# The mLSTM mixing stage of a fused block: exponents by matmul, values in four column strips

## Chip, cores and metric

One core of a Trainium2 chip runs the whole program. The metric is device time in microseconds, from launch to the last output.

## What is computed

The program is two layers: cross attention, a mixture of experts, mLSTM mixing, and a gated feed-forward. The change is in the mLSTM mixing, cut here to what it must compute. There are 8 batches of 256 positions, 16 heads of 32 channels; q is the normed residual, k and v are the context; F is the running sum of log forget gates, `a = input gate - F`.

```python
log_D = where(s >= t, F[s] - F[t] + ig[t], -inf)
D = exp(log_D - max_t(log_D))                # = exp(a[t] - M[s]),  M[s] = running max of a
C = (q @ k.T) / sqrt(32) * D
h = C @ v / (max(|C.sum(-1)|, exp(-max_log_D)) + 1e-6)
hn = (h - mean(h)) * rsqrt(var(h) + 1e-6) * ln_scale
x = x + tanh(g_xattn[1]) * hn
```

## The kernel before

`mlstm` runs three parts, each a block of its own with a barrier at its end: `row_stats`, `gates` and `mix`. `gates` makes the gate rows (128 rows, one for each batch and head, 256 positions each) and writes normed queries and context, turned and cut into a high and a low half, to the DRAM tensor `xT`. It stores `-M` as `nm` (L1845) and keeps `a` as columns in `acol` (L1958).

`mix` goes over 8 batches n, and over 16 heads h in each, with two halves (u) of every input buffer. C is held transposed, keys on partitions: 256 columns for the first 128 keys and 128 for the second, as the upper triangle's other block is empty (`SW` = 384).

- SyncE's queue loads, for each batch: queries `qs` and keys `ks` in three parts each (L2049, six transfers of 512 KB with rows of 1 KB, each to 32 partitions); then `-M` spread to all partitions in `D0` (L2055, L2056, 3 MB); then the context `cx` (L2059). It loads batch n when batch n-2 is done.
- GpSimd copies the context into `va`, 33 columns for each head, the 33rd all ones (L2023), and masks the triangle in `D0` (L2030). ScalarE waits for both masks of the batch before its first exponential.
- ScalarE makes D of each head by two exponentials, 256 and 128 columns, with `acol` as bias (L2112, L2113), and one square root for each batch (L2117).
- TensorE works in pairs of heads: `scores` (L2075, two matmuls a head, four PSUM banks) of the next pair, then `values` (L2089 to L2091): three fp32 matmuls a head with 128 columns of C as the weights and 33 columns of `va` moving, so that row sums come out as the 33rd column.
- VectorE multiplies scores by D for each head (L2192), copies the results out (L2129), and between the heads of batch n does the 17 steps of `finish` for batch n-1: divide, mean, variance, root, scale, add to the residual, and the sums `bn_stats` for the next norm.

Of the kernel before, what the change touches and what calls it, by code (L numbers as in the profile page):

```python
# [6 lines left out]
BF16 = mybir.dt.bfloat16  # L7
# [1711 lines left out]
def mlstm(nc, io, X, K, S):  # L1719

    with ExitStack() as outer:
        o = Room(nc, outer, "ml")
        mean = o.sb("mean", [P, NT])
        rstd = o.sb("rstd", [P, NT])
        acol = o.sb("acol", [P, 2, CT, B * NH])
        en = o.sb("en", [P, CT, B * NH])
        row_stats(nc, K, "ml_st", 1e-5, mean, rstd)
        gates(nc, io, X, K, S, mean, rstd, acol, en)  # L1730
        mix(nc, io, X, K, S, acol, en)


def gates(nc, io, X, K, S, mean, rstd, acol, en):
# [3 lines left out]
    with ExitStack() as ctx:  # L1738
# [19 lines left out]
        nM = r.sb("nM", [P, C])  # L1758
        ps_q = r.ps("ps_q", [P, 2, 512])
# [25 lines left out]
        nM_stored = r.sem("nM_stored")  # L1785
# [34 lines left out]
        def _(sp):  # L1820
# [27 lines left out]
            sp.wait_ge(nM_stored, 16)  # L1848

        @block.tensor  # L1850
        def _(pe):
# [32 lines left out]
            for k, src in enumerate((a, mx)):  # L1884
                for ct in range(CT):
                    last = nc.tensor.transpose(ps_b[:, k * C + ct * P:k * C + ct * P + P],
                                               src[:, ct * P:ct * P + P], ident[:])
# [3 lines left out]
        def _(act):  # L1891
# [13 lines left out]
            nc.scalar.activation(en[:], acol[:, 1], ACT.Exp, scale=-1.0)  # L1905

        @block.vector
        def _(dve):
# [45 lines left out]
            c(nc.vector.tensor_tensor(mx[:], Fc[:], M[:], ALU.add))  # L1954
            c(nc.vector.tensor_scalar(nM[:], M[:], -1.0, None, ALU.mult))
            dve.sem_inc(rows_ready, 1)
            dve.wait_ge(cols, 1)
            nc.vector.tensor_copy(acol[:].rearrange("p j c h -> p (j c h)"), ps_b[:]).then_inc(cols_ready, 1)  # L1958


def mix(nc, io, X, K, S, acol, en):

    gate = K["gate"]
    with ExitStack() as ctx:
        r = Room(nc, ctx, "mx")
# [26 lines left out]
        mixed = r.sem("mixed")  # L1992
        h_copied = r.sem("h_copied")
        var_ready = r.sem("var_ready")
        root = r.sem("root")
        df = r.sem("df")
# [15 lines left out]

        @block.gpsimd
        def _(pool):
            nc.gpsimd.memset(va[:], 1.0).then_inc(made, 1)
            pool.wait_ge(made, 1)

            def batch(n, g, u):
                pool.wait_ge(c_in, 16 * n + 16)
                if past(n, 2):  # L2020
                    pool.wait_ge(mixed, NH * n - NH)
                pool.sem_inc(apart, 1)
                nc.gpsimd.tensor_copy(va[:, u, :, :].rearrange("p c (h w) -> p c h w", w=HW)[:, :, :, 0:DH],  # L2023
                                      cx[:].rearrange("p c (h d) -> p c h d", d=DH)).then_inc(va_ready, 1)
# [12 lines left out]
        def _(sp):
            sp.dma_start(lnb[:], row_of(io["l1_ln_scale"])).then_inc(ln_in, 16)
            vc = io["ctx"].rearrange("b (c p) t -> b p c t", p=P)
            rows = S["nm"].rearrange("(b a h) s -> b a (h s)", b=B, a=1)  # L2040

            def batch(n, g, u):
                if past(n, 2):
                    sp.wait_ge(scored, NH * n - NH)
                x = S["xT"][n]
                for k, (q, c) in enumerate(((0, 0), (1, 0), (0, 1))):
                    for j, (dst, part) in enumerate(((qs, q), (ks, c))):
                        v = x[part, HC * j:HC * j + HC].rearrange("c (h d) s -> d (c h) s", d=DH)
                        sp.dma_start(dst[DH * k:DH * k + DH, u, :, :], v).then_inc(q_in[u], 16)  # L2049
                if past(n, 2):  # L2050
                    sp.wait_ge(d_ready, NH * n - NH)
                    sp.sem_inc(apart, 1)

                v = rows[n].broadcast_to([P, NH * C]).rearrange("p (h s) -> p h s", h=NH)
                sp.dma_start(D0[:, u, :, 0:C], v).then_inc(spread[u], 16)  # L2055
                sp.dma_start(D0[:, u, :, C:SW], v[:, :, P:C]).then_inc(spread[u], 16)  # L2056
                if past(n, 1):
                    sp.wait_ge(va_ready, n)
                sp.dma_start(cx[:], vc[n]).then_inc(c_in, 16)  # L2059
# [4 lines left out]
        def _(pe):  # L2064
            def scores(n, g, u, pair):
                if pair == 0:
                    pe.wait_ge(q_in[u], 96 * g + 96)
                heads = (2 * pair, 2 * pair + 1)
                if past(n, 1) or pair >= 2:
                    pe.wait_ge(c_ready, NH * n + 2 * pair - 2)  # L2070
                for h in heads:


                    for lo, t in ((P, P), (0, 0)):
                        last = nc.tensor.matmul(ps_s[:, h % 4, lo:lo + C], ks[:, u, h, t:t + P].bitcast(F32R),  # L2075
                                                qs[:, u, h, :].bitcast(F32R), start=True, stop=True)
                last.then_inc(scored, 2)

            def values(n, g, u, pair):
                if pair == 0:  # L2080
                    pe.wait_ge(va_ready, n + 1)
                if pair % 4 == 0 and past(n, 1):
                    pe.wait_ge(h_copied, 2 * n - 1 + pair // 4)
                for h in (2 * pair, 2 * pair + 1):
                    pe.wait_ge(c_ready, NH * n + h + 1)
                    at = slice((h % 8) * HW, (h % 8) * HW + HW)
                    v = [va[:, u, ct, h * HW:h * HW + HW] for ct in range(CT)]
# [890 lines left out]
```

## Time and profile before

| | |
|---|---|
| time of three runs | 2594.9, 2595.85, 2604.54 us (median 2595.85) |
| the profiled execution, its own time | 2587.33 us, of which the span is 2585.6 |
| TensorE, VectorE, ScalarE, GpSimd busy | 2003.2, 1221.6, 828.6, 1028.0 us |
| `gates` | until 1347 us |
| `mix` | 1347 to 1635 us |
| mean granted TensorE clock | 0.823 |

The clock is given as a share of 2.4 GHz: 1.00 is 2.4 GHz and 0.50 is 1.2 GHz. A matmul's duration runs to the end of its drain, so that durations of matmuls in a row overlap: what one costs is read from start to start. fp32 matmuls are shown as two records each; a matmul in fp32r or bf16 as one.

### The profile page before, as it was taken

To read this page: it belongs to the slowest core of one execution; us is meant where nothing else is said; L and a number is where in the kernel's file an instruction comes from. 1 tells how busy PE (TensorE), PEld (TensorE's weight loads), DVE (VectorE), ACT (ScalarE), POOL (GpSimd) and SP (SyncE) were. 2 spreads that over 40 slices of the span, in tenths; PEclk is the share of its full clock that TensorE was granted. 3 is DMA by queue.
4 is the path that set the end of the run, shared out by engine and by line. 5 is a ranking of instruction groups with operands and counts; after the bars stand their busy time and mean duration, and the time that the engine had idled before them with its cause. 6 is when DMAs were issued, how large, how long until landed. Compare 5 with 4: busy or idle time off the path is not lost. (4 is left out here: it accounts for less than half of the span.)

```text
span 2585.6 us, 32105 instructions
## 1 busy us (share of the span) xinstructions
PE 2003.2 (77%) x8408; PEld 1298.1 (50%) x8408; DVE 1221.6 (47%) x2331; ACT 828.6 (32%) x1522; POOL 1028.0 (40%) x1016
## 2 busy tenths in 40 slices
PE   4859999995430999994565999649999999799960
PEld 2412223231320555552565899648787878645430
DVE  6977888882651111123422777833433333211225
ACT  1116666663000222220013445123333333234314
POOL 2322333332676445544431122254445444334533
PEclk9969999997555999997555555569999999999985
DMA  4453344440115999997679995593101000194549
GB/s 152 162 115 70 89 91 92 91 86 27 34 44 194 284 304 305 309 308 208 186 202 230 232 239 121 177 346 140 50 0 49 0 17 0 39 332 82 94 80 177
DMA packets 287889, 372.19 MB, mean 144 GB/s; under 512 B 40676, under 2 KB 188612, under 8 KB 287812
## 3 DMA queue, kind: packets, MB, share of 16 engines
q1 hardware_dynamic: 240292, 295.38, 40.3%
q0 software_dynamic: 34720, 63.34, 12.0%
q10 hardware_dynamic: 12800, 12.58, 1.4%
q8 instruction: 32, 0.52, 0.1%
q14 instruction: 45, 0.37, 0.1%
HBM read 265.67 MB, written 105.56 MB: 144 GB/s over the span
## 5 line engine op out<-in xcount | busy, mean ns | idle before, releaser
L797 DVE TENSOR_REDUCE sm_negm<-sm_ps_m 128x1 f32<-128x512 f32 x512 | 329.5, 688 | 81.0 <-PE sm_ps_m L692 79.0
L770 ACT ACTIVATE sm_P<-sm_ps_s 128x1024 f32<-128x1024 f32 x256 | 248.3, 1021 | 145.4 <-PE sm_ps_s L701 144.0
L2465 POOL TENSOR_TENSOR dn_wp<-dn_w,dn_wm 128x1024 fp32r<-128x1024 f32 x64 | 154.0, 2407 | 244.4 <-DVE dn_wm L2406 244.4
L692 PE MATMUL sm_ps_m<-sm_K,sm_Q 105*128 105x512 bf16 x512 | 182.7, 400 | 39.9 <-DMA sm_K<-scr_mk 22.5
L2350 PE MATMUL dn_ps_g<-dn_dT,dn_wp 128*128 128x512 f32 x768 | 186.8, 392 | 28.1 <-POOL dn_wp L2465 27.9
L2336 PE MATMUL dn_ps_o<-dn_wdp,dn_hp 128*128 128x512 f32 x768 | 184.9, 390 | 5.8 <-DVE dn_hp L2426 5.8
L2420 DVE TENSOR_TENSOR dn_h<-dn_g,dn_ps_u 128x512 f32<-128x512 f32 x64 | 44.0, 688 | 305.3 <-ACT dn_g L2382 305.3
L2350 PE MATMUL dn_ps_u<-dn_dT,dn_wp 128*128 128x512 f32 x768 | 184.5, 389 | 0.0
L1580 PE MATMUL m0e_ps_g<-m0e_wgu,m0e_xeT 128*128 128x384 f32 x512 | 176.6, 488 | 0.0
L2350 PEld LDWEIGHTS dn_ps_g<-dn_dT,dn_wp 128*128 128x128 f32 x768 | 145.2, 190 | 59.8 <-issue 27.8
L2336 PEld LDWEIGHTS dn_ps_o<-dn_wdp,dn_hp 128*128 128x128 f32 x768 | 143.8, 188 | 37.1 <-issue 6.9
L701 PE MATMUL sm_ps_s<-sm_Q,sm_K 108*128 108x512 bf16 x512 | 154.5, 384 | 7.1 <-DMA sm_Q<-scr_mx 6.5
L2350 PEld LDWEIGHTS dn_ps_u<-dn_dT,dn_wp 128*128 128x128 f32 x768 | 144.1, 188 | 30.0
L1511 POOL DMA_INDIRECT scr_y<-m0e_oe,m0e_idx x64 | 101.3, 1582 | 132.9 <-DVE m0e_oe L1656 72.4
L932 POOL DMA_INDIRECT scr_table<-r_pair,r_rowi x128 | 127.2, 994 | 57.8 <-issue 38.9
L1647 DVE SCALAR_TENSOR_TENSOR m0e_h<-m0e_ps_g,m0e_tab,m0e_sg 128x192 f32<-128x192 f32 x64 | 26.8, 418 | 250.8 <-ACT m0e_sg L1625 250.8
L2648 PE MATMUL f1e_ps_g<-f1e_wgu,f1e_xeT 128*128 x312 | 143.1, 602 | 1.3 <-SPq L2608 1.3
L713 PE MATMUL sm_ps_o<-sm_P,sm_Vg 128*32 128x512 f32 x1024 | 137.0, 607 | 0.7 <-ACT sm_P L770 0.7
L692 PEld LDWEIGHTS sm_ps_m<-sm_K,sm_Q 105*128 105x128 bf16 x512 | 49.4, 98 | 171.3 <-DVE sm_negm L797 78.0
L2192 DVE SCALAR_TENSOR_TENSOR mx_C<-mx_ps_s,mx_D 128x384 f32<-128x384 f32 x128 | 69.8, 551 | 107.8 <-ACT mx_D L2113 59.3
L1599 PE MATMUL m0e_ps_d<-m0e_wdn,m0e_hT 96*128 96x512 f32 x256 | 120.3, 593 | 0.0
L1580 PEld LDWEIGHTS m0e_ps_g<-m0e_wgu,m0e_xeT 128*128 128x128 f32 x512 | 93.5, 193 | 51.9 <-issue 1.1
(342 smaller groups left out, 3789.2 us busy)
## 6 DMA issues: line engine op xcount, KB each, us to landing
m0e_wgu<-in_L_ffn_wg SPq DMA_DIRECT2D x64, 384.0 KB, 6.6
m0e_wgu<-in_L_ffn_wu SPq DMA_DIRECT2D x64, 384.0 KB, 7.8
m0e_wdn<-in_L_ffn_wd SPq DMA_DIRECT2D x64, 384.0 KB, 6.3
mx_D<-scr_nm SPq DMA_DIRECT2D x8, 2048.0 KB, 19.1
sm_Q<-scr_qs SPq DMA_DIRECT2D x192, 64.0 KB
sm_K<-scr_ks SPq DMA_DIRECT2D x192, 64.0 KB
mx_qs<-scr_xT SPq DMA_DIRECT2D x24, 512.0 KB
mx_ks<-scr_xT SPq DMA_DIRECT2D x24, 512.0 KB
```

Of the source, the lines that this page charges most:

```text
L692: nc.tensor.matmul(ps_m[:, bank(place(k)), :], Q[0:MAXROW, u, h, t * P:t * P + P], Kk[0:MAXROW, u, h, :], start=True, stop=True).then_inc( ...
L701: last = nc.tensor.matmul(ps_s[:, hp, h, :], Kk[0:NROW, w, 2 * hp + h, s * P:s * P + P], Q[0:NROW, w, 2 * hp + h, :], start=True, stop=True)
L713: last = nc.tensor.matmul(ps_o[32 * h:32 * h + 32, :], Vg[:, w % 2, s, h, :], Pe[:, 2 * (s % 2) + h // 2, h % 2, :], start=(s == 0), stop= ...
L770: nc.scalar.activation(Pe[:, 2 * (s % 2) + hp, :, :], ps_s[:, hp, :, :], ACT.Exp)\
L797: nc.vector.tensor_reduce(negm[:, u % 2, k:k + 1], ps_m[:, bank(place(k)), :], AX.X, ALU.max, negate=True).then_inc(m_read, 1)
L932: pool.indirect_dma_start(out=S["table0"].rearrange("c b w -> (c b) w"), out_offset=bass.IndirectOffsetOnAxis(ap=rowi[:, u % 2, k:k + 1], ...
L1580: last = nc.tensor.matmul(ps_g[:, u % 2, 0:2 * I], xeT[:, u % 2, c * P:c * P + P], wgu[:, u, :, c * I:c * I + I], start=(c == 0), stop=(c ...
L1599: last = nc.tensor.matmul(ps_d[:, u % 2, :], hT[:, u % 2, c * P:c * P + P], wdn[:, u, c, :], start=(c == 0), stop=(c == 1))
L2336: ins = nc.tensor.matmul(ps_o[:, t, :], hp[:, u, a, t * P:t * P + P], wdp[:, u, b, :], start=(first and j == 0), stop=(last and j == 2))
L2350: ins = nc.tensor.matmul(ps[:, u, :], wp[:, u, a, j, c, :], dT[:, q % 2, b, c, :].bitcast(F32R), start=(c == 0 and k == 0), stop=(c == HC ...
L2465: nc.gpsimd.tensor_tensor(wp[:, u, 1], w[:, :, :, bass.ds(P * ic, P)], wm[:], ALU.subtract)\
L2648: last = nc.tensor.matmul(ps_g[:, n % 2, 0:2 * I], xeT[:, n % 2, c * P:c * P + P], wgu[:, e, :, c * I:c * I + I].rearrange("p a k i -> p ( ...
```

## The change

In `gates`, `a` and `-M` are each cut into three bf16 parts (`split3`, eight VectorE operations), and stored as `gr`; `-M` is no longer spread and `a` no longer turned. In `mix`:

- `exponents`: the exponent `a[t] - M[s]` is made in PSUM by matmuls of six bf16 rows (three parts of `a` against ones, ones against three parts of `-M`), 256 and 128 columns, and the mask is added by two matmuls of `one` (an identity) with `above` (0 or -1e30), 128 columns each. ScalarE takes one exponential of 384 columns from PSUM. The spread, GpSimd's masks and its copy of the context are gone.
- `values`: the operands change places. 32 columns of context are the weights, C moves, and the four heads of a group write to four strips of 32 PSUM partitions. `denominators` sums C in the same form once more, with a column of ones as the weight (`pick`). Both are fp32, both for the group before.
- `turn`: ScalarE copies a group's result to SBUF and TensorE transposes it, two for each group and two more for each batch's sums.
- Scores and exponents have two PSUM banks each (scores had four); C has eight buffers (four before).
- `finish` has 13 steps: VectorE takes the mean straight from PSUM, the square goes to ScalarE, and the product with `ln_scale` and the residual add go to GpSimd; the division is folded into the final scale. `bn_stats` of batch n-2 follow heads 2 and 3.
- SyncE still issues every load, in another order: `gr`, queries, keys, context; and it first waits for two of GpSimd's memsets, which fill `ra` and `rm` (6 partitions x 8192 bf16).

Steps of `finish` that only moved are left out here.

```diff
-            sp.wait_ge(rows_ready, 1)
-            sp.dma_start(S["nm"], nM[:]).then_inc(nM_stored, 16)
+            for k in range(2):
+                sp.wait_ge(parts_ready, k + 1)
+                sp.dma_start(S["gr"][k].rearrange("j p s -> p j s"), rows3[:, k]).then_inc(parts_stored, 16)
...
+            for k, src in enumerate((a, nM)):
+                split3(nc.vector, c, [rows3[:, k, j, :] for j in range(3)], rest[:], src[:])
+                dve.sem_inc(parts_ready, 1)
...
+            for k, part in enumerate(parts):
+                v = S["xT"][n][part, HC * side:HC * side + HC].rearrange("c (h d) s -> d (c h) s", d=DH)
+                eng.dma_start(dst[DH * k:DH * k + DH, u, :, :], v).then_inc(landed[u], 16)
...
+            nc.gpsimd.memset(ra[:], 1.0).then_inc(made, 1)
+            nc.gpsimd.memset(rm[:], 1.0).then_inc(made, 1)
+            nc.gpsimd.memset(one[:], 0.0).then_inc(made, 1)
+            nc.gpsimd.memset(above[:], 0.0).then_inc(made, 1)
+            nc.gpsimd.memset(pick[:], 0.0).then_inc(made, 1)
+            pool.wait_ge(made, 5)
+            nc.gpsimd.affine_select(out=one[:], in_=one[:], compare_op=ALU.not_equal, fill=1.0, base=0,
...
+                pool.wait_ge(scaled, n + 1)
+                h2 = hv[:].rearrange("p (c h) d -> p c (h d)", c=CT)
+                x = X[:, bass.ds(CT * n, CT), :]
                 pool.sem_inc(apart, 1)
+                nc.gpsimd.tensor_tensor(h2, h2, gl[:].unsqueeze(1).broadcast_to([P, CT, T]), ALU.mult).then_inc(weighted, 1)
+                pool.wait_ge(weighted, n + 1)
                 pool.sem_inc(apart, 1)
+                nc.gpsimd.tensor_tensor(x, x, h2, ALU.add).then_inc(finished, 1)
...
+            sp.wait_ge(made, 2)
             def batch(n, g, u):
                 if past(n, 2):
+                    sp.wait_ge(d_summed, NH * n - NH)
+                    sp.sem_inc(apart, 1)
+                for k, (dst, at) in enumerate(((ra, 0), (rm, 3))):
+                    sp.dma_start(dst[at:at + 3, u, :, :], S["gr"][k][:, bass.ds(NH * n, NH), :]).then_inc(r_in[u], 16)
+                if past(n, 2):
                     sp.wait_ge(scored, NH * n - NH)
+                    sp.sem_inc(apart, 1)
+                load_stack(sp, qs, u, n, (0, 1, 0), 0, q_in)
+                load_stack(sp, ks, u, n, (0, 0, 1), 1, k_in)
                 if past(n, 2):
+                    sp.wait_ge(denned, G4 * n - G4)
                     sp.sem_inc(apart, 1)
+                sp.dma_start(cx[:, u], vc[n]).then_inc(c_in[u], 16)
...
+            def exponents(n, u, h):
+                if past(n, 1) or h >= 2:
+                    pe.wait_ge(d_ready, NH * n + h - 1)
+                d = ps_d[:, h % 2, :]
+                nc.tensor.matmul(d[:, 0:C], ra[:, u, h, 0:P], rm[:, u, h, :], start=True, stop=False, skip_group_check=True)
+                nc.tensor.matmul(d[:, 0:P], one[:], above[:], start=False, stop=True, skip_group_check=True)
+                nc.tensor.matmul(d[:, C:SW], ra[:, u, h, P:C], rm[:, u, h, P:C], start=True, stop=False, skip_group_check=True)
+                nc.tensor.matmul(d[:, C:SW], one[:], above[:], start=False, stop=True, skip_group_check=True)\
+                    .then_inc(d_summed, 1)
+            def scores(n, u, h):
+                if past(n, 1) or h >= 2:
+                    pe.wait_ge(c_ready, NH * n + h - 1)
+                for lo, t in ((P, P), (0, 0)):
+                    last = nc.tensor.matmul(ps_s[:, h % 2, lo:lo + C], ks[:, u, h, t:t + P].bitcast(F32R),
+                                            qs[:, u, h, :].bitcast(F32R), start=True, stop=True)
+                last.then_inc(scored, 1)
+            def columns(n, u, j, out, stationary, first, last_group):
+                for ct, (lo, hi, at) in enumerate(((0, C, 0), (P, C, C))):
+                    for i in range(HG):
+                        h = HG * j + i
+                        last = nc.tensor.matmul(out[DH * i:DH * i + DH, lo:hi], stationary(ct, i, h),
+                                                Cm[:, h % (2 * HG), at:at + hi - lo], start=(first and ct == 0),
+                                                stop=(last_group and ct == 1), skip_group_check=True)
+                return last
+            def values(n, g, u, j):
+                pe.wait_ge(c_ready, NH * n + HG * j + HG)
+                if j == 0:
+                    pe.wait_ge(c_in[u], 16 * g + 16)
+                if past(n, 1) or j >= 1:
+                    pe.wait_ge(v_copied, G4 * n + j)
+                columns(n, u, j, ps_v[:, 0:C], lambda ct, i, h: cx[:, u, ct, DH * h:DH * h + DH], True, True)\
+                    .then_inc(valued, 1)
+            def denominators(n, g, u, j):
+                if j == 0 and past(n, 1):
+                    pe.wait_ge(n_read, n)
+                columns(n, u, j, ps_n[:, 0, :], lambda ct, i, h: pick[:, DH - 1 - j:2 * DH - 1 - j], j == 0, j == G4 - 1)\
+                    .then_inc(denned, 1)
...
+            def turn(n, g, u, j):
+                pe.wait_ge(v_copied, G4 * n + j + 1)
+                if j == 0 and past(n, 1):
+                    pe.wait_ge(h_read, n)
+                for ct in range(CT):
+                    last = nc.tensor.transpose(ps_t[:, ct, P * j:P * j + P], hT[:, j % 2, ct * P:ct * P + P], ident[:])
+                last.then_inc(turned, 1)
+                if j == G4 - 1:
+                    pe.wait_ge(den_copied, n + 1)
+                    for ct in range(CT):
+                        last = nc.tensor.transpose(ps_n[:, 1, ct * P:ct * P + P], dT[:, ct * P:ct * P + P], ident[:])
+                    last.then_inc(den_turned, 1)
...
+                pe.wait_ge(r_in[u], 32 * g + 32)
+                for h in range(NH):
+                    j, i = h // HG, h % HG
+                    exponents(n, u, h)
+                    if h == 0:
+                        pe.wait_ge(q_in[u], 48 * g + 48)
+                        pe.wait_ge(k_in[u], 48 * g + 48)
+                    scores(n, u, h)
+                    if past(n, 1) or j > 0:
+                        back = earlier(n, g, u, j)
+                        if i == 1:
+                            values(*back)
+                        elif i == 2:
+                            denominators(*back)
+                        elif i == 3:
+                            turn(*back)
...
+            def copy_values(n, g, u, j):
+                act.wait_ge(valued, G4 * n + j + 1)
+                if past(n, 1) or j >= 2:
+                    act.wait_ge(turned, G4 * n + j - 1)
+                nc.scalar.activation(hT[:, j % 2, :], ps_v[:, 0:C], ACT.Copy).then_inc(v_copied, 1)
...
+                    nc.scalar.activation(D[:, h % 4, :], ps_d[:, h % 2, 0:SW], ACT.Exp).then_inc(d_ready, 1)
+                    if past(n, 1) or j > 0:
+                        back = earlier(n, g, u, j)
+                        if i == 2:
+                            copy_values(*back)
+                        elif i == 3 and j == 0:
+                            copy_denominators(n - 1)
+                    if past(n, 1):
+                        if h == SQUARE_AT:
+                            square(n - 1)
+                        elif h == ROOT_AT:
+                            take_root(n - 1)
...
+                    dve.wait_ge(turned, G4 * n + G4)
+                    ins = nc.vector.tensor_reduce(st[:], h3, AX.X, ALU.add)
+                elif k == 1:
+                    dve.wait_ge(den_turned, n + 1)
+                    v = ps_n[:, 1, :].rearrange("p (c i j) -> p c i j", c=CT, i=HG)[:, :, :, 0:G4]
+                    nc.vector.tensor_copy(nr[:].rearrange("p (c j i) -> p c i j", c=CT, j=G4), v).then_inc(n_read, 1)
+                    ins = nc.vector.tensor_scalar(st[:], st[:], 1.0 / DH, None, ALU.mult)
+                elif k == 2:
+                    if past(n, 1):
+                        dve.wait_ge(finished, n)
+                    nc.vector.tensor_tensor(hv[:], h3, st[:].unsqueeze(2).broadcast_to(wide), ALU.subtract).then_inc(h_read, 1)
...
+                    if i == 0 and (past(n, 1) or j >= 2):
+                        dve.wait_ge(denned, G4 * n + j - 1)
+                    nc.vector.scalar_tensor_tensor(out=Cm[:, h % (2 * HG), :], in0=ps_s[:, h % 2, 0:SW], scalar=DH ** -0.5,
                                                    in1=D[:, h % 4, :], op0=ALU.mult, op1=ALU.mult).then_inc(c_ready, 1)
...
+FINISH = 13
+FINISH_AT = {4: (0,), 5: (1, 2), 6: (3,), 7: (4, 5), 10: (6, 7), 11: (8, 9), 13: (10, 11), 14: (12,)}
+SQUARE_AT, ROOT_AT = 8, 12
```

## Rows read from the trace of the kernel before

**Rows 1.** The page: granted TensorE clock in 40 slices of 64.6 us.
```profile
PEclk9969999997555999997555555569999999999985
```
**Rows 2.** Stages: window, length, busy us of each engine, clock, DMA share, GB/s.
```profile
1240.00:1347.00 107.00, 83.33 (x392) 81.06 (x392) 38.04 (x81) 16.17 (x24) 40.68 (x17) 0.50 0.70 200
1347.00:1385.00 38.00, 2.08 (x8) 1.78 (x8) 0.00 (x0) 0.43 (x2) 6.82 (x4) 0.50 1.07 225
1385.00:1620.00 235.00, 219.09 (x1016) 217.27 (x1016) 162.95 (x263) 114.90 (x278) 43.07 (x21) 0.50 0.88 197
```
**Rows 3.** Costliest groups by line, 1347 to 1640 us: busy, mean ns, idle before.
```profile
L2090 PE MATMUL mx_ps_h<-mx_va,mx_C 128*128 128x33 f32 x256 | 78.8, 402 | 0.0
...
L2075 PE MATMUL mx_ps_s<-mx_qs,mx_ks 96*128 96x256 f32 x256 | 76.5, 451 | 22.7 <-DMA mx_ks<-scr_xT 22.7
...
L2192 DVE SCALAR_TENSOR_TENSOR mx_C<-mx_ps_s,mx_D 128x384 f32<-128x384 f32 x128 | 69.8, 551 | 107.8 <-ACT mx_D L2113 59.3 <-PE mx_ps_s L2075 46.7
...
L2030 POOL TENSOR_SCALAR_AFFINE_SELECT mx_D<-mx_D 128x2048 f32<-128x2048 f32 x16 | 38.6, 2433 | 0.0
```
**Rows 4.** Timeline of TensorE over one pair of heads.
```profile
1388.77 1.20 PE L2075 MATMUL mx_ps_s<-mx_qs,mx_ks 96*128 96x256 f32 x4
1389.77 0.47 PE L2089 MATMUL mx_ps_h<-mx_va,mx_C 128*128 128x33 f32 x2
...
1392.18 0.56 PE L2075 MATMUL mx_ps_s<-mx_qs,mx_ks 96*128 96x256 f32 x1
```
**Rows 5.** Timeline from the last gate row to the first product.
```profile
1343.87 0.34 SPq L1845 DMA_DIRECT2D scr_nm<-mg_nM  x1
...
1347.45 0.43 SPq L2049 DMA_DIRECT2D mx_qs<-scr_xT  x1
...
1367.69 2.08 PE L2075 MATMUL mx_ps_s<-mx_qs,mx_ks 96*128 96x256 f32 x8 [22.67 <-DMA mx_ks<-scr_xT]
...
1385.51 2.59 DVE L2192 SCALAR_TENSOR_TENSOR mx_C<-mx_ps_s,mx_D 128x384 f32<-128x384 f32 x4 [39.77 <-ACT mx_D L2113]
```
**Rows 6.** Timeline of TensorE in the attention stage; L713 writes four column strips.
```profile
564.85 0.59 PE L692 MATMUL sm_ps_m<-sm_K,sm_Q 105*128 105x512 bf16 x2
565.38 1.06 PE L713 MATMUL sm_ps_o<-sm_P,sm_Vg 128*32 128x512 f32 x8
566.37 0.28 PE L743 MATMUL sm_ps_m<-ident,sm_negm 128*16 128x128 f32 x1
```
**Rows 7.** Stretches of 4 us in attention and at the dense stage's start.
```profile
598.00:602.00 4.00, 2.42 (x18) 0.58 (x14) 0.00 (x0) 2.33 (x3) 0.53 (x2) 1.00 0.21 71
...
1716.00:1720.00 4.00, 3.43 (x8) 2.79 (x9) 1.03 (x2) 2.34 (x2) 3.51 (x4) 0.50 1.05 388
1720.00:1724.00 4.00, 4.00 (x18) 3.20 (x18) 0.00 (x0) 0.00 (x0) 3.53 (x3) 0.93 1.06 388
```
**Rows 8.** Groups by line in attention: an exponential from PSUM, a bf16 weight load.
```profile
L770 ACT ACTIVATE sm_P<-sm_ps_s 128x1024 f32<-128x1024 f32 x256 | 248.3, 1021 | 145.4 <-PE sm_ps_s L701 144.0
...
L692 PEld LDWEIGHTS sm_ps_m<-sm_K,sm_Q 105*128 105x128 bf16 x478 | 46.2, 97 | 132.3 <-DVE sm_negm L797 63.4 <-DVE sm_res L813 22.2 <-issue 9.2
```
**Rows 9.** Timeline of TensorE in `gates`: fp32 transposes.
```profile
1252.21 1.06 PE L1860 MATMUL mg_ps_c<-ident,mg_cx 128*128 128x128 f32 x4
1253.06 1.06 PE L1860 MATMUL mg_ps_q<-ident,mg_xn 128*128 128x128 f32 x4
```
**Rows 10.** Groups by line: a reduction on VectorE, ScalarE's table load, in the mixing.
```profile
L2165 DVE TENSOR_REDUCE mx_st<-mx_sq 128x32 f32<-128x1024 f32 x8 | 9.7, 1213 | 0.0
...
L2117 ACT ACT_TABLE_LOAD x7 | 9.0, 1283 | 0.1
```
**Rows 11.** Groups by line on GpSimd: a memset and a product, elsewhere in the kernel.
```profile
L1815 POOL TENSOR_TENSOR mg_xl<-mg_xT,mg_xh 128x1024 f32<-128x1024 f32 x16 | 40.4, 2523 | 48.8 <-DVE mg_xh L1929 48.8
...
L349 POOL MEMSET at_V<- 128x8704 f32 x1 | 7.3, 7347 | 21.2 <-POOLq L46 21.2
```
**Rows 12.** A stretch in which only queries, keys and `-M` are loaded.
```profile
1353.00:1357.00 4.00, 0.00 (x0) 0.00 (x0) 0.00 (x0) 0.00 (x0) 0.00 (x0) 0.50 1.14 190
```
**Rows 13.** Timeline of VectorE behind the last head.
```profile
1619.85 0.71 DVE L2129 COPY mx_hr<-mx_ps_h 128x528 f32<-128x528 f32 x1 [0.15 <-PE mx_ps_h L2091]
...
1632.73 1.42 DVE L2182 BATCH_NORM_STATS2 bn<-residual 128x6 f32<-128x512 f32 x2
```

More of the change, by code:

```diff
@@ L1758, in gates @@
         nM = r.sb("nM", [P, C])
+        acol = r.sb("acol", [P, CT, B * NH])
+        rest = r.sb("rest", [P, C])
+        rows3 = r.sb("rows3", [P, 2, 3, C], BF16)
         ps_q = r.ps("ps_q", [P, 2, 512])
@@ L1883, in _ @@
             pe.wait_ge(rows_ready, 1)
[L1884 to L1887, printed above, removed]
+            for ct in range(CT):
+                last = nc.tensor.transpose(ps_b[:, ct * P:ct * P + P], mx[:, ct * P:ct * P + P], ident[:])
             last.then_inc(cols, 1)
@@ L1991, in mix @@
         c_ready = r.sem("c_ready")
-        mixed = r.sem("mixed")
-        h_copied = r.sem("h_copied")
+        valued = r.sem("valued")
+        denned = r.sem("denned")
+        v_copied = r.sem("v_copied")
+        den_copied = r.sem("den_copied")
+        turned = r.sem("turned")
+        den_turned = r.sem("den_turned")
+        n_read = r.sem("n_read")
+        h_read = r.sem("h_read")
+        squared = r.sem("squared")
         var_ready = r.sem("var_ready")
         root = r.sem("root")
+        scaled = r.sem("scaled")
+        weighted = r.sem("weighted")
+        finished = r.sem("finished")
         df = r.sem("df")
@@ L2064, in _ @@
         def _(pe):
[L2065 to L2087, printed above, removed]
-                    out, c = ps_h[:, h // 8], Cm[:, h % 4, :]
-                    nc.tensor.matmul(out[:, 0, at], c[:, 0:P], v[0], start=True, stop=True)
-                    nc.tensor.matmul(out[:, 1, at], c[:, P:C], v[0], start=True, stop=False)
-                    nc.tensor.matmul(out[:, 1, at], c[:, C:SW], v[1], start=False, stop=True).then_inc(mixed, 1)
@@ L2093, in batch @@
-            def batch(n, g, u):
-                for pair in range(NH // 2):
-                    if pair + 1 < NH // 2:
-                        scores(n, g, u, pair + 1)
-                    elif not (isinstance(n, int) and n == B - 1):
-                        scores(n + 1, g + u, 1 - u, 0)
-                    values(n, g, u, pair)
-            scores(0, 0, 0, 0)
+            pe.wait_ge(made, 8)
+            def exponents(n, u, h):
[7 more added lines that the diff above has]
+                    .then_inc(d_summed, 1)
@@ L2102, in _ @@
             batches(pe, batch)
+            last = (B - 1, B // 2 - 1, 1, G4 - 1)
+            values(*last)
+            denominators(*last)
+            turn(*last)
         @block.scalar
         def _(act):
+            def copy_values(n, g, u, j):
[3 more added lines that the diff above has]
+                nc.scalar.activation(hT[:, j % 2, :], ps_v[:, 0:C], ACT.Copy).then_inc(v_copied, 1)
@@ new lines, in copy_denominators, with square, take_root @@
+            def copy_denominators(n):
+                act.wait_ge(denned, G4 * n + G4)
+                if past(n, 1):
+                    act.wait_ge(den_turned, n)
+                nc.scalar.activation(dT[:], ps_n[:, 0, :], ACT.Copy).then_inc(den_copied, 1)
+            def square(n):
+                act.wait_ge(h_read, n + 1)
+                nc.scalar.activation(sq[:], hv[:], ACT.Square).then_inc(squared, 1)
+            def take_root(n):
+                act.wait_ge(var_ready, n + 1)
+                nc.scalar.activation(rs[:], vs[:], ACT.Sqrt).then_inc(root, 1)
@@ L2203, in _ @@
+                    if past(n, 2) and h in (2, 3):
+                        row_sums(n - 2, h - 2)
             batches(dve, batch)
[L2204 removed]
+            for ct in range(CT):
+                row_sums(B - 2, ct)
             for k in range(FINISH):
[L2206 to L2212 removed]
@@ L2213 @@
-ROOT_AT = 14
+                finish(B - 1, k)
+            for ct in range(CT):
+                row_sums(B - 1, ct)
+FINISH = 13
+FINISH_AT = {4: (0,), 5: (1, 2), 6: (3,), 7: (4, 5), 10: (6, 7), 11: (8, 9), 13: (10, 11), 14: (12,)}
+SQUARE_AT, ROOT_AT = 8, 12
 def dense_ffn(nc, io, S, rowi, pair):
```

207 lines of the change are left out of this document (90 added, 117 removed).

## The prediction

> **What bounds the kernel now.** The page's clock line comes first: the granted clock is 2.4 GHz in most slices but 1.2 GHz from the 21st to the 27th (1292 to 1745 us), which hold `gates` and `mix` [rows 1]. The stage windows say what works there: in the 235 us of the mixing TensorE is busy for 219, VectorE for 163, and the DMA share is 0.88 (it stands over 1.0 until the last batch's loads are in); ahead of it 38 us pass almost without compute [rows 2]. TensorE sets the pace. The timeline shows its unit: a pair of heads takes 3.41 us start to start, of which the four score matmuls take 0.85 to 1.0 and the twelve value records the rest, 0.213 us each, though only 33 columns move: loading 128 fp32 columns of C is what each pays for [rows 4]. Eight pairs are 27.3 us; a batch takes 235 / 8 = 29.4, the other 2 us go at the batch's start, where ScalarE waits for GpSimd's masks.
>
> **The start.** Today the gates' last store goes out at 1343.87, the first load of the mixing at 1347.45, and the first product runs at 1385.51: it waited for the spread of `-M` and its mask, not for the scores of 1367.69 [rows 5]. After, the eight split operations of 128x256 come between. A VectorE operation of 384 columns takes 0.551 [rows 3]; 0.4 each is 3.2 us, of which the last store covers nothing, so the first possible load is at about 1350.4. Then SyncE stands behind two memsets of 8192 elements. One of 8704 took 7.35 us [rows 11], so 6.9 each, 13.8 in all, unless six partitions of bf16 go quicker than 128 of fp32: the bounds are 0 and 13.8, I take 13.8 because length, not partitions, has set such times. Everything else queues behind that: the rows `gr`, then six transfers of 524 KB, 3.15 MB. That form of load moved 190 GB/s with the engines full [rows 12]: 16.6 us. With 2 us until the first packets move (an estimate) the keys are in at 1364.2 + 2 + 16.6 = 1382.8, the first product at 1383.5: 2 us earlier than now. The spread that is removed pays for little more than the memsets.
>
> **TensorE per batch.** Exponents: 256 + 128 + 128 + 128 = 640 columns. At 2.4 GHz 512 columns of bf16 are 0.213 us (two of them fit ahead of the next group, 0.53 from start to start [rows 6]), so 0.27, or four weight loads of 0.097 = 0.39 [rows 8]; between, 0.35. Scores: 0.43 a head at 1.2 GHz [rows 4], 0.21 at 2.4. Together 0.56 a head, 9.0 a batch. Values: four strips of 512 columns took 0.99 us from their start to the next matmul's [rows 6]; if they ran one after another it would be 3.4. Here 384 columns move, 0.64 of streaming by the same rate, plus what entering and leaving the strips costs, 0.24 by the same rows (0.53 - 0.43 ahead, 0.99 - 0.85 behind): 0.88. Eight such blocks a batch (values and denominators): 7.0. Ten transposes: four take 0.85 at 1.2 GHz [rows 9], so 0.21, or half of it: 1.5. Sum: 17.5 us at 2.4 GHz. At 1.2 GHz it is 0.533 + 0.427 = 0.96 a head, 15.4; eight blocks of 1.76, 14.1; transposes 2.1: 31.5, more than today's 29.4.
>
> **So the clock decides.** In the mixing it stays at 1.2 GHz although TensorE is busy nearly throughout, doing 33-column matmuls; in `gates`, with transposes and 32-column matmuls, as well [rows 2]. In attention, with 512-column matmuls and the same strips, it stands at 2.4 GHz, even in a stretch where TensorE works 2.42 of 4 us; the dense stage began at 0.50 and stood at 0.93 in its next stretch of 512-column matmuls [rows 7]. The new mixing is of the attention's kind: every matmul but the transposes streams 128 to 256 columns. I take 2.4 GHz from the first batch's early heads on.
>
> The Trainium skill (TensorE: Matmul & The Clock Gate, Part 4: PE-mode transpose) says of transposes that they do not count as work for the clock, and gives some 275 ns for one in a kernel. The trace agrees on the first (`gates` stood at 0.50) and has 0.21 us for the fp32 form. By the page's figure the ten would take 2.8 us and the batch's TensorE sum would be 18.8.
>
> **VectorE per batch.** 16 products of 0.55 [rows 3], 8.8. Of `finish`: three operations of 1024 elements and one reduction of the squares at 1.21 [rows 10], 4.8 (a read from PSUM is not dearer: the products have it); nine small ones of 0.17 to 0.34, 2.1; two `bn_stats` of 0.7, 1.4. Sum 17.2, today about 20.4. Gone are two copies, one product, the square (to ScalarE), the scale and the residual add (to GpSimd: 2.5 us each [rows 11], 5 us a batch on an otherwise empty engine, beside products that read PSUM). ScalarE: 16 x 0.45 (between nothing and 1.02 for 1024 columns [rows 8]), five copies, the square 1.0, the root and two table loads of 1.28 [rows 10]: about 13 us, hidden.
>
> **Waits that are added.** At head 3 of each batch TensorE's `turn` stands before `den_copied`, and behind it the exponents of head 4: ScalarE's copy comes behind its exponential of head 3, about 1 us, of which VectorE has 1.2 us of `bn_stats` to cover all. At head 5 VectorE waits for `finished` of the batch before that: GpSimd's two operations start behind head 14 and have seven heads, 9 us, for 5. Values wait for the copy of the group before, which is three heads old. SyncE waits at the context for `denned`, behind 16 us of its own loads. None of these is on the path while a batch takes over 18 us; if GpSimd took over 9 us its excess would be VectorE's.
>
> **Loads per batch.** 3.15 MB at 190 GB/s, 16.6, and 0.52 MB of context at about 300, 1.7: with gaps 18.5 us, started when batch n-2 is done and needed one batch later. Today's 6.8 MB fill the queue; after, they are hidden if a batch takes 18.5 or more, and are its floor.
>
> **The batch.** Three resources of 17.2 to 18.5, with only two score banks between TensorE and VectorE. Head by head the later one counts: heads with values or denominators are 1.44 on TensorE (heads 1, 2, 6, 9, 13), heads with long steps are 1.8 to 2.4 on VectorE (4, 5, 10, 14), the others 0.56 to 1.24. The larger ones sum to 20.9; two heads of buffering give back some 1.4. Then the root: behind head 12 ScalarE loads a table, takes the root when VectorE's variance is there, loads back, and only then makes D of head 13, 2.1 us later; VectorE has 0.6 of work for it: 1.5 lost. 19.5 + 1.5 = 21. Bounds 18.5 and 24.
>
> **The end.** Now 14.3 us from the last matmul (1619.85) to the end of `bn_stats` (1634.15) [rows 13]. After: last values, copy, denominators, copy and transposes 3.5; three long steps and small ones 7; the square 1.0; two GpSimd operations 5.0; `bn_stats` 1.4; handshakes 1: 19 us.
>
> **Sum**, against the profiled execution: 1383.5, 18 for batch 0 (no finish in it), 7 x 21 = 147, 19: the mixing ends at 1567.5 in place of 1634.2, 67 us earlier. 2587.3 - 67 = 2520. The median shown is 8.5 above that execution, so I predict 2529. What follows starts behind a barrier and does not change.
>
> **Rivals.**
> - *Clock stays at 1.2 GHz* (the slower side). Speaks for it: TensorE busy for 219 of 235 us did not lift it here. Against: rows 7. TensorE's 31.5 us then set the batch: 1383.5 + 252 + 19 = 1654.5, +20: 2616. It decides from a batch of 29 us on, where the gain at the start and the longer end cancel. Chance 0.12.
> - *Clock swings.* With two banks TensorE pauses at every long VectorE step and at the root. The batch would be about 26: 1383.5 + 20 + 182 + 19 = 1604.5, -30: 2566. Chance 0.15. The Trainium skill (TensorE: Matmul & The Clock Gate, A second HAM failure mode: psum-queue depth-cycling) describes such swings from brief pauses at PSUM banks; in rows 7 attention pauses so too and stays at 1.00.
> - *The loads set the pace.* Buffering works better than I allow, the root hides, and the batch falls to the floor of 18.5: 67 + 17 = 84 earlier: 2512. Chance 0.12.
> - *As summed*, a batch of 19.5 to 23.5: 2518 to 2546. Chance 0.58. Something not seen, 0.03.
>
> **How the numbers follow.** About 0.5% (13 us) is what a measurement tells from no change: faster is below 2583. Faster holds the main case, the floor and most of the swing: 0.83; slower is the cold clock: 0.11; the rest 0.06. The range leaves out the cold clock and the far ends: 2505 to 2590; the main case alone is 2518 to 2546.
>
> **What would show it.** Right: clock 0.9 or more from 1390 on; first product near 1383, behind two memsets of 6.9; blocks of values of 0.9 us from start to start for 16 records; VectorE over 80% busy in a batch; batch near 21 us; a gap of VectorE at head 13 behind two table loads. Wrong: clock 0.50; strips one after another (2.6 us a block); a batch start waiting for keys (loads under 170 GB/s); GpSimd's operations over 5 us, holding the next mean.

## The result, and the profile after

The changed kernel takes 2664.23 us (median of 4 runs, 2663.03 to 2665.1), the kernel before 2597.32 beside it (4 runs, 2594.9 to 2604.54). The ratio is 1.0253, with a 95% interval of 1.0231 to 1.0274: slower, where 2529 was forecast, and outside the range. The profiled execution has a span of 2661.0 us.

The page's clock line of the kernel after, 40 slices of 66.5 us, against [rows 1]:

```profile
PEclk9969999996556999995555555559999999989995
```

From the 19th slice to the 27th (1197 to 1796 us) every slice reads 5, which is 1.2 GHz, and the mixing lies in it whole, as it did before: the slices do not rise where its first heads should have lifted them. A window over the whole of the new mixing says what works (window, length, busy us of TensorE, weight loads, VectorE, ScalarE, GpSimd, clock, DMA share, GB/s):

```profile
1392.00:1694.00 302.00, 301.71 (x1867) 155.73 (x1866) 122.98 (x246) 99.75 (x195) 32.95 (x14) 0.50 0.45 86
```

TensorE is busy for 301.7 of 302 us, at 1.2 GHz. VectorE has fallen from about 70% busy in [rows 2] to 41%, the DMA share from 0.88 to 0.45: the change did relieve them, and all of it went into one engine. A batch takes (1689.62 - 1392.07) / 8 = 37.2 us, from the first product on VectorE to the last; it was 29.4. Two rows of the waits of the kernel after, 1345 to 1720 us (in total, times, longest), show who stands behind whom. TensorE's own waits inside the batches are short: those of its weight loads for ScalarE's D are 6.6 us in all, 0.3 at the longest.

```profile
ACT mx_D L2215 <- PE mx_ps_d L2114: 233.9, 114, 20.3
DVE mx_C L2307 <- PE mx_ps_s L2121: 162.8, 96, 27.1
```

The timeline of TensorE over two heads of the kernel after, the second followed by strips (start, length, row counts x columns), and of its weight loads over one of them, which answer to [rows 4, 6]:

```profile
1519.56 0.39 PE L2111 MATMUL mx_ps_d<-mx_rm,mx_ra 6*128 6x256 bf16 x1
...
1520.36 0.77 PE L2121 MATMUL mx_ps_s<-mx_qs,mx_ks 96*128 96x256 f32 x2
1521.07 0.39 PE L2111 MATMUL mx_ps_d<-mx_rm,mx_ra 6*128 6x256 bf16 x1
1521.39 0.29 PE L2112 MATMUL mx_ps_d<-mx_above,mx_one 128*128 128x128 bf16 x1
1521.61 0.28 PE L2113 MATMUL mx_ps_d<-mx_rm,mx_ra 6*128 6x128 bf16 x1
1521.82 0.29 PE L2114 MATMUL mx_ps_d<-mx_above,mx_one 128*128 128x128 bf16 x1
1521.87 0.78 PE L2121 MATMUL mx_ps_s<-mx_qs,mx_ks 96*128 96x256 f32 x2
1522.57 1.51 PE L2130 MATMUL mx_ps_v<-mx_C,mx_cx 128*32 128x256 f32 x16
1524.01 0.39 PE L2111 MATMUL mx_ps_d<-mx_rm,mx_ra 6*128 6x256 bf16 x1
```

```profile
1521.06 0.10 PEld L2111 LDWEIGHTS mx_ps_d<-mx_rm,mx_ra 6*128 6x128 bf16 x1 [0.22 <-issue]
1521.38 0.10 PEld L2112 LDWEIGHTS mx_ps_d<-mx_above,mx_one 128*128 128x128 bf16 x1 [0.22 <-issue]
1521.60 0.10 PEld L2113 LDWEIGHTS mx_ps_d<-mx_rm,mx_ra 6*128 6x128 bf16 x1
1521.82 0.10 PEld L2114 LDWEIGHTS mx_ps_d<-mx_above,mx_one 128*128 128x128 bf16 x1
```

Read the starts, not the lengths, since the lengths overlap. A head is 1.50 us, without strips behind it (1519.56 to 1521.07) as with them (1521.07 to 1522.57), where 0.96 was forecast for this clock. 256 columns take 0.32 to the next start and 128 take 0.22: at 1.2 GHz they stream for 0.213 and 0.107, so each has another 0.107 in it. The second fence says what: each weight load of 0.10 begins only when the matmul before it is over (1521.38, 1521.60, 1521.82), with nothing under which it could hide. The sixteen strip matmuls cost no more than was forecast: 1522.57 to 1524.01 is 1.44 for sixteen matmuls, 1.76 forecast.

The start, timeline of SyncE's queue, GpSimd and the first product on VectorE of the kernel after; the stages ahead of the mixing ran 7.0 us later in this execution than in [rows 5] (VectorE starts `mg_mx`, just ahead of the new split, at 1350.08, and at 1343.04 in the kernel before):

```profile
1357.45 0.36 SPq L2082 DMA_DIRECT2D mx_gl<-in_L_xattn_ln_scale  x1
1357.79 6.91 POOL L2054 MEMSET mx_ra<- 6x8192 bf16 x1 [17.74 <-POOLq L46]
1364.65 7.20 POOL L2055 MEMSET mx_rm<- 6x8192 bf16 x1
1371.87 0.29 SPq L2090 DMA_DIRECT2D mx_ra<-scr_gr  x1
...
1392.07 0.56 DVE L2307 SCALAR_TENSOR_TENSOR mx_C<-mx_ps_s,mx_D 128x384 f32<-128x384 f32 x1 [27.09 <-PE mx_ps_s L2121]
```

Less 7.0, the first load goes out at 1350.4 (1350.4 forecast) and the first product runs at 1385.0 (1383.5 forecast). The two memsets of six partitions take 14.1 us and SyncE's loads of the batch stand behind both.

### The profile page after: what moved, and what is told of

Its sections match the earlier page's. It is cut to its first block and busy times, and to the rows that moved or that the text cites. A ratio compares the mean times of both kernels' runs of the same rounds, so it can differ in the third digit from the quotient of the medians.

```text
span 2661.0 us, 33876 instructions
## 1 busy us (share of the span) xinstructions
PE 2084.2 (78%) x9254; PEld 1234.8 (46%) x9254; DVE 1186.2 (45%) x2324; ACT 815.5 (31%) x1442; POOL 1031.6 (39%) x1015
## 5 line engine op out<-in xcount | busy, mean ns | idle before, releaser
L713 PE MATMUL sm_ps_o<-sm_P,sm_Vg 128*32 128x512 f32 x1024 | 136.4, 604 | 0.7 <-ACT sm_P L770 0.7
L2215 ACT ACTIVATE mx_D<-mx_ps_d 128x384 f32<-128x384 f32 x128 | 62.9, 491 | 234.5 <-PE mx_ps_d L2114 233.9
L2073 POOL TENSOR_TENSOR mx_hv<-mx_hv,mx_gl 128x1024 f32<-128x1024 f32 x8 | 18.8, 2350 | 295.3 <-DVE mx_hv L2285 295.3
## 6 DMA issues: line engine op xcount, KB each, us to landing
mx_ks<-scr_xT SPq DMA_DIRECT2D x24, 512.0 KB, 13.8
```

The costliest lines, as they stand in the source:

```text
L713: last = nc.tensor.matmul(ps_o[32 * h:32 * h + 32, :], Vg[:, w % 2, s, h, :], Pe[:, 2 * (s % 2) + h // 2, h % 2, :], start=(s == 0), stop= ...
```

## Experiments

Two theories. **Row counts** (S in the expectations): a matmul on 6 rows leaves the array divided otherwise than one on 96 or 128, and at each change the next weight load waits for the matmul to end; this makes the head long and keeps the clock down. **The kind of work**: the clock stays down, as in the mixing before, because the matmuls are short and mixed with transposes and strips; the row count costs nothing. The first two runs set these against each other, and against L, by which every short bf16 matmul pays its weight load; later runs divide the first theory.

**e1_rows128**: all operands of the exponents on 128 rows. `ra` is zero below row 6, so the sums are the same; columns, matmuls and loads are as many as before. VectorE's added memset is 3.47 us at the start.

```diff
-        ra = r.sb("ra", [6, 2, NH, C], BF16)
-        rm = r.sb("rm", [6, 2, NH, C], BF16)
+        ra = r.sb("ra", [P, 2, NH, C], BF16)
+        rm = r.sb("rm", [P, 2, NH, C], BF16)
...
+            pool.wait_ge(zeroed, 1)
+            nc.gpsimd.memset(ra[0:6], 1.0).then_inc(made, 1)
...
+            nc.vector.memset(ra[:], 0.0).then_inc(zeroed, 1)
```

> The changed kernel with the exponent operands on 128 rows in place of 6 (the added rows are zero on one side, so the sum is the same). Theory S (between a matmul of 6 rows and one of 128 the weight load is not hidden, because the array changes its row division): the four weight loads of 0.107 a head go under other matmuls, a head falls from 1.50 to about 1.07 us start to start at 1.2 GHz, the mixing by some 55 us, ratio to the kernel before 1.00 to 1.01. If the clock then also rises to 2.4 GHz (theory C: it was the low density of the six-row matmuls that kept it down), the ratio is 0.96 to 0.98. Theory L (a short bf16 matmul always pays its weight load): a head stays at 1.50 and the ratio at 1.025, clock 0.50.

Measured: 2544.07 us, ratio to the kernel before 0.9794 [0.9757, 0.983]: 120 us less than the changed kernel for 122 more rows of zeros. Its window of the mixing, and then TensorE's timeline: the scores of two neighbouring heads at the start, still at 1.2 GHz; a head with strips at 1.2 GHz, shortly behind a pause of 1.14 us; one at 2.4 GHz, with the strips that follow the next:

```profile
1400.00:1570.00 170.00, 146.58 (x1801) 101.92 (x1800) 116.12 (x240) 94.23 (x189) 28.86 (x13) 0.98 0.76 147
```

```profile
1394.93 0.78 PE L2123 MATMUL mx_ps_s<-mx_qs,mx_ks 96*128 96x256 f32 x2
...
1396.02 0.78 PE L2123 MATMUL mx_ps_s<-mx_qs,mx_ks 96*128 96x256 f32 x2
...
1504.55 0.40 PE L2113 MATMUL mx_ps_d<-mx_rm,mx_ra 128*128 128x256 bf16 x1
1504.74 0.32 PE L2114 MATMUL mx_ps_d<-mx_above,mx_one 128*128 128x128 bf16 x1
1504.85 0.31 PE L2115 MATMUL mx_ps_d<-mx_rm,mx_ra 128*128 128x128 bf16 x1
1504.96 0.32 PE L2116 MATMUL mx_ps_d<-mx_above,mx_one 128*128 128x128 bf16 x1
1505.03 0.78 PE L2123 MATMUL mx_ps_s<-mx_qs,mx_ks 96*128 96x256 f32 x2
1505.73 1.11 PE L2132 MATMUL mx_ps_n<-mx_C,mx_pick 128*32 128x256 f32 x16
...
1508.36 0.27 PE L2113 MATMUL mx_ps_d<-mx_rm,mx_ra 128*128 128x256 bf16 x1
...
1508.93 0.28 PE L2113 MATMUL mx_ps_d<-mx_rm,mx_ra 128*128 128x256 bf16 x1
...
1509.60 0.86 PE L2132 MATMUL mx_ps_v<-mx_C,mx_cx 128*32 128x256 f32 x16
1510.39 0.28 PE L2113 MATMUL mx_ps_d<-mx_rm,mx_ra 128*128 128x256 bf16 x1
```

At 1.2 GHz a head without strips is 1.09 (1394.93 to 1396.02) and one with strips behind it 1.18 (1504.55 to 1505.73), where both were 1.50. The steps of the exponents in the latter are 0.19, 0.11, 0.11: streaming alone. Without strips the gain is 0.41, which is one load of 0.10 for each of the four changes of row count. At 2.4 GHz the head is 0.57 (1508.36 to 1508.93). The clock is 0.98 with the same transposes and strips as in the changed kernel, so the kind of work did not hold it down.

**e2_order**: the changed kernel with its two six-row matmuls side by side and the two masks behind them. The same four matmuls; the row count changes twice a head in place of four times.

```diff
                 nc.tensor.matmul(d[:, 0:C], ra[:, u, h, 0:P], rm[:, u, h, :], start=True, ...)
+                nc.tensor.matmul(d[:, C:SW], ra[:, u, h, P:C], rm[:, u, h, P:C], start=False, ...)
                 nc.tensor.matmul(d[:, 0:P], one[:], above[:], start=False, ...)
-                nc.tensor.matmul(d[:, C:SW], ra[:, u, h, P:C], rm[:, u, h, P:C], start=True, ...)
```

> The changed kernel with the two six-row matmuls of a head side by side, then the two mask matmuls: two changes of row division a head less, same matmuls. Theory S: 0.1 to 0.2 us a head less, 13 to 27 us in all, ratio 1.015 to 1.02. Theory L: no change, ratio 1.025.

Measured: 2617.39 us, 1.0061 [1.0024, 1.0098], 47 us less than the changed kernel. The window, and TensorE in a stretch at 1.2 GHz:

```profile
1400.00:1645.00 245.00, 235.43 (x1811) 128.18 (x1810) 119.66 (x241) 95.99 (x190) 28.34 (x12) 0.62 0.54 103
```

```profile
1498.82 0.39 PE L2111 MATMUL mx_ps_d<-mx_rm,mx_ra 6*128 6x256 bf16 x1
...
1500.11 0.39 PE L2111 MATMUL mx_ps_d<-mx_rm,mx_ra 6*128 6x256 bf16 x1
1500.30 0.31 PE L2112 MATMUL mx_ps_d<-mx_rm,mx_ra 6*128 6x128 bf16 x1
1500.54 0.29 PE L2113 MATMUL mx_ps_d<-mx_above,mx_one 128*128 128x128 bf16 x1
...
1501.39 1.51 PE L2130 MATMUL mx_ps_v<-mx_C,mx_cx 128*32 128x256 f32 x16
```

Six rows behind six rows take 0.19 to the next start, not 0.32; the step to 128 rows still costs its load (0.24 for 128 columns). Without strips the head is 1.29 (1498.82 to 1500.11), in the middle between the 1.50 of four changes and the 1.09 of none: again 0.10 for each change. So it is not every short bf16 matmul that pays (L). With strips it is 1.28. The clock is 0.62 in the mean, and goes up in some stretches only; that is the part of the 47 us that the expectation did not have.

**e3_early**: the two memsets moved, in the changed kernel, to GpSimd at the end of the gates' block, where it is idle; the buffers are made one level up for it.

```diff
+            nc.gpsimd.memset(ra[:], 1.0)
+            nc.gpsimd.memset(rm[:], 1.0)
...
-            nc.gpsimd.memset(ra[:], 1.0).then_inc(made, 1)
-            nc.gpsimd.memset(rm[:], 1.0).then_inc(made, 1)
...
-            sp.wait_ge(made, 2)
```

> The changed kernel with GpSimd's two memsets moved behind its last operation in the gates' block, where it is idle. The memsets took 6.9 and 7.2 us and SyncE's first load of the mixing waited for them 14.3 us, so the first product comes 14 us earlier and the kernel is 13 to 14 us faster than the changed one, ratio 1.020. Rival: the gates' end waits for the memsets instead, and less than 5 us is gained.

Measured: 2653.85 us, 1.0221 [1.0186, 1.0257]: 10 us less than the changed kernel, where 13 to 14 were expected, and the two intervals overlap. In the profiles, from VectorE's `mg_mx` to the first product it is 30.9 us here and 42.0 in the changed kernel. Part of what is missing shows: VectorE's next operation, `mg_nM`, takes 2.78 us beside the second memset, and 0.29 in the changed kernel. The memsets are a small part of the loss.

**e5_rows64** and **e6_rows96**: e1's edit with 64 and with 96 in place of P. They ask whether the rows or the divisions of the array count.

```diff
-        ra = r.sb("ra", [P, 2, NH, C], BF16)
-        rm = r.sb("rm", [P, 2, NH, C], BF16)
+        ra = r.sb("ra", [64, 2, NH, C], BF16)
+        rm = r.sb("rm", [64, 2, NH, C], BF16)
```

> As e1_rows128, with the exponent operands on 64 rows, that is half the array's height. Theory S (what costs is the change between a division of the rows and the undivided array, and 64 rows still are a division): a head stays at 1.50 us at 1.2 GHz and the ratio near 1.02. Theory R (what costs is that the matmul has few rows, and the cost and the clock follow their number): something between the kernels with 6 and with 128 rows, ratio 0.99 to 1.01, clock above 0.50 for part of the mixing.

> As e1_rows128, with 96 rows, as many as the scores have. Theory S: no division is left (scores of 96 rows stand beside masks of 128 without a gap), so the same as with 128 rows: head of 1.18 us at 1.2 GHz, clock 1.00 for most of the mixing, ratio 0.98. Theory R: a little slower than with 128 rows, ratio 0.985 to 1.00.

Measured: with 64 rows 2667.7 us, 1.0271 [1.0244, 1.0299]; with 96 rows 2551.05, 0.9821 [0.9805, 0.9838]. The window of the one and of the other:

```profile
1400.00:1690.00 290.00, 290.00 (x1783) 150.54 (x1782) 117.49 (x236) 95.75 (x187) 28.25 (x12) 0.50 0.46 87
```

```profile
1400.00:1580.00 180.00, 152.57 (x1847) 105.55 (x1845) 119.87 (x247) 95.91 (x192) 33.09 (x14) 0.96 0.75 141
```

64 rows are as slow as 6 and 96 as good as 128, within the intervals: it isn't the amount of rows but a step between 64 and 96. The scores have 96 rows and the masks 128, and these two never disturbed each other.

**e8_fill**: the changed kernel, six rows and all, with two matmuls of 512 columns on zeros ahead of each head's exponents, overwritten by them. 256 matmuls more, to part the clock from the exposed loads.

```diff
+                for _ in range(2):
+                    nc.tensor.matmul(d, one[:], fill[:], start=True, stop=True, skip_group_check=True)
                 nc.tensor.matmul(d[:, 0:C], ra[:, u, h, 0:P], rm[:, u, h, :], start=True, ...)
```

> The changed kernel, six rows as it was, with two matmuls more in front of each head's exponents: 512 bf16 columns of zeros each, 128 rows, into the same bank, which the exponents then overwrite. That is 0.85 us more of streaming a head at 1.2 GHz. Theory C (the clock stays at 1.2 GHz because the array streams too small a part of the time, the rest going to exposed weight loads): the clock rises for much of the mixing, and the kernel is no slower or even faster than the changed one for all the added work, 2560 to 2670. Theory F (changing the row division itself keeps the clock down): clock 0.50, a head of 2.36 us, 109 us slower, about 2770, ratio 1.067.

Measured: 2628.12 us, 1.0104 [1.0076, 1.0133]: 36 us less than the changed kernel, with more work. Two windows, and TensorE in the second:

```profile
1400.00:1460.00 60.00, 58.16 (x331) 26.06 (x335) 14.36 (x27) 11.96 (x27) 0.00 (x0) 0.59 0.56 101
1460.00:1660.00 200.00, 194.00 (x1656) 100.75 (x1680) 102.97 (x210) 81.51 (x159) 28.28 (x12) 1.00 0.49 96
```

```profile
1531.95 0.59 PE L2114 MATMUL mx_ps_d<-mx_fill,mx_one 128*128 128x512 bf16 x2
1532.48 0.28 PE L2115 MATMUL mx_ps_d<-mx_rm,mx_ra 6*128 6x256 bf16 x1
1532.69 0.23 PE L2116 MATMUL mx_ps_d<-mx_above,mx_one 128*128 128x128 bf16 x1
1532.85 0.23 PE L2117 MATMUL mx_ps_d<-mx_rm,mx_ra 6*128 6x128 bf16 x1
1533.01 0.23 PE L2118 MATMUL mx_ps_d<-mx_above,mx_one 128*128 128x128 bf16 x1
...
1533.37 0.61 PE L2114 MATMUL mx_ps_d<-mx_fill,mx_one 128*128 128x512 bf16 x2
```

The loads are still exposed at 2.4 GHz: 0.21, 0.16 and 0.16 to the next start, where streaming alone is 0.107, 0.053 and 0.053. But once the clock is up a head with 0.53 of added work takes 1.42, less than the 1.50 without it. So two things act: the exposed loads, and the clock, which was 0.50 with them and 1.00 with them once streaming was added.

**e4_both**: e1 and e3 together, all rows made during the gates (VectorE writes the zeros at their start).

```diff
-            gates(nc, io, X, K, S, mean, rstd, en)
-            mix(nc, io, X, K, S, en)
+            gates(nc, io, X, K, S, mean, rstd, en, ra, rm)
+            mix(nc, io, X, K, S, en, ra, rm)
...
+            pool.wait_ge(zeroed, 1)
+            nc.gpsimd.memset(ra[0:6], 1.0)
+            nc.gpsimd.memset(rm[:], 1.0)
```

> 128 rows as in e1_rows128, and the memsets out of the way as in e3_early (the zeros by VectorE at the start of the gates' block). If the two gains are independent: e1's 2544 less the 14 to 17 us that SyncE waits at the mixing's start, 2528 to 2532, ratio 0.973 to 0.975. Rival: VectorE's 3.5 us at the gates' start pushes the whole block, and the gain is 3 us smaller.

Measured: 2535.82 us, 0.9765 [0.9733, 0.9796], the best version with e7, ahead of both kernels. It is 8 us under e1, where 12 to 16 were expected, and the two intervals overlap. In the profiles the start gave what was expected: from `mg_mx` to the first product it is 28.5 us, 45.5 in e1; but the stages ahead of it stand 5.3 us later in e4's execution than in e1's. Here the root's stall can be seen, timeline of VectorE and ScalarE, and two rows of the waits of VectorE:

```profile
1484.48 1.28 ACT L2209 ACT_TABLE_LOAD   x1
...
1485.77 0.23 ACT L2209 ACTIVATE mx_rs<-mx_vs 128x32 f32<-128x32 f32 x1
1486.02 1.28 ACT L2217 ACT_TABLE_LOAD   x1
1487.91 0.56 DVE L2309 SCALAR_TENSOR_TENSOR mx_C<-mx_ps_s,mx_D 128x384 f32<-128x384 f32 x1 [1.90 <-ACT mx_D L2217]
```

```profile
DVE mx_C L2309 <- ACT mx_D L2217: 38.2, 40, 2.2
DVE bn L2300 <- POOL residual L2079: 17.8, 8, 5.1
```

**e7_sums**: e4 with the `bn_stats` of batch n - 2 behind heads 8 and 12 in place of 2 and 3, since they wait for GpSimd's residual there.

```diff
-                    if past(n, 2) and h in (2, 3):
-                        row_sums(n - 2, h - 2)
+                    if past(n, 2) and h in (8, 12):
+                        row_sums(n - 2, h // 12)
```

> e4_both with bn_stats of batch n-2 behind heads 8 and 12 in place of 2 and 3. In e4_both VectorE waits there for GpSimd's residual add, 17.8 us in all of which 5 are the tail, and it is idle 1.9 us behind head 12 for the table load. If that wait is on the path: 8 to 13 us faster than e4_both, about 2525, ratio 0.972. Rival: TensorE or the loads fill the gap, less than 4 us.

Measured: 2535.38 us, 0.9755 [0.9738, 0.9773]: no gain where 8 to 13 us were expected, so the rival holds. The wait for the residual fell from 17.8 us in eight to 9.4 in two, and the wait for ScalarE's D rose from 38.2 to 42.1. The wait was real, but taking it away did not shorten the kernel.

## Why the prediction was wrong

**The step that failed** is "The new mixing is of the attention's kind: every matmul but the transposes streams 128 to 256 columns. I take 2.4 GHz from the first batch's early heads on", and with it the term "0.533 + 0.427 = 0.96 a head". Both took a matmul's cost to be its columns. Attention's matmuls have 105, 108 and 128 rows, so their row count never crosses the step; the new exponents cross it four times a head. That exposes the loads: 1.50 a head at 1.2 GHz, 0.54 above the forecast, of which e1 gives back 0.41 in a head without strips. With strips it gives back 0.32; part of what remains there is the entry into the strips, which the forecast had in its price of the blocks. And the clock stays at 0.50 through the whole mixing, which e8 shows to be no matter of idle time, for TensorE idles less in the changed kernel than in e8.

**How much is which.** Half of the 128 heads have strips behind them: 64 x 0.41 + 64 x 0.32 = 47 us of e1's 120; about 73 are then the clock. The price of a head with strips rests on one stretch of e1 at 1.2 GHz, so the split is an estimate; that both act is shown by e1's and e8's rows. It meets another number: 37.2 a batch less 47 / 8 is 31.3, and 31.5 is what the prediction had for a batch at 1.2 GHz. That e2 falls between (two changes a head, clock 0.62, 47 us gained) fits.

The Trainium skill (TensorEngine Tiling (Array Packing), Key Properties) says that a change of the tiling mode drains TensorE, and its Available Configurations list divisions of 64 and of 32 rows. The runs fit this: the step lies between 64 and 96 rows, and a change costs 0.10 to 0.11 us, one load that is not hidden. That a new division of the array is the reason is argued from there; no run shows it by itself. The prediction priced entering and leaving the column strips, and never asked what six rows do.

**The rival** of the cold clock had the right sign and place and too small a size. It gave 2616 from a batch of 31.5; measured were 37.2. Its sum with the right head: 16 x 1.50 = 24.0, eight strips of 1.44 are 11.5, five pairs of transposes of 0.56 are 2.8 (2.1 forecast), together 38.3 against 37.2, so with the exposed loads TensorE's own work accounts for the whole batch. The argument against it, "rows 7", compared clock and busy share and left the row counts out. In [rows 1] it reads the low slices as the 21st to the 27th; they are the 20th to the 26th (1228 to 1681 us), which changes nothing in the argument.

**The steps that held.** The start: first load 1350.4, memsets 14.1 against 13.8 and not shorter for six partitions, first product 1385.0 against 1383.5; e3 gives back 10 us. The end: from the last product (1690.2) to the end of `bn_stats` (1709.1) 19 us, as forecast. Its last row, against [rows 13]:

```profile
1707.80 1.29 DVE L2298 BATCH_NORM_STATS2 bn<-residual 128x6 f32<-128x512 f32 x2 [5.07 <-POOL residual L2076]
```

**The rest of the sum at 2.4 GHz**, which only e1 could show: head 0.57 (0.56 forecast), strips 0.79 (0.88), batch (1569.5 - 1394.65) / 8 = 21.9 (21), total 2544 (2529). The root cost 1.9 to 2.2 us a batch in e4, 1.5 forecast. A transpose took 0.11 in e1 (two from 1499.94 to 1500.16), 0.15 forecast. The prediction took `gates` at 0.50 as evidence on transposes; 32-column matmuls ran among them, and no run parts the two. Two things of this part were off: VectorE is busy for 68% of e1's window, not over 80%, and "None of these is on the path" missed the 17.8 us for the residual, though e7 shows that they were worth nothing by themselves.

**Open.** What the clock asks for is not settled, only that TensorE's busy records don't tell it: 0.50 at 301.7 of 302 us busy, 0.98 at 146.6 of 170. Changes of row count are one way to the low clock and not the only one: the mixing of the kernel before stood at 0.50 as well, and its matmuls have 96 and 128 rows [rows 2, 3]. What held the clock there was not tested. The 15 us from 2529 to e1's 2544 were not divided further.

## What to carry to other kernels

Before a clock or a column count is taken over from another stage, compare the row counts of neighbouring matmuls: a small one (6 or 64 rows here) among full ones exposes loads on both sides, and the start-to-start distance, not the record's length, shows it. Filling the operands up to the neighbours' rows with zeros costs one memset, and was worth 120 us here. Where that can't be done, put the small ones side by side, which was worth 47.

## What the runs showed of the hardware

- A matmul on 6 or 64 rows among ones on 96 and 128 exposed loads of 0.107 us; on 96 or 128 rows it did not. A load takes 0.10 at either clock, so at 2.4 GHz it is twice the 0.053 that 128 columns stream.
- TensorE busy for 99.9% of 302 us ran at 1.2 GHz; with 256 matmuls of 512 columns more, 200 us ran at 2.4 GHz and the kernel was 36 us shorter.
- GpSimd's memset went by length: 8192 elements of bf16 took 7.08 us on 6 partitions and 6.91 on 128 (e1); VectorE filled the 128 in 3.47, as 4096 elements of uint32.
- While such a memset ran, VectorE's scale of 512 elements took 4.30 us in the kernel after; in e1, where it started ahead of GpSimd's memsets, 0.36. In e3 `mg_nM` took 2.78 beside a memset and 0.29 without.
